# Decoder layer on eight cores: the causal mask of the own units' key scores, written by TensorE instead of applied by GpSimd

### What is the reference?

```python
scores = jnp.einsum('bqhd,bkhd->bhqk', q, k) * scale
causal = jnp.tril(jnp.ones((t, t), dtype=bool))
scores = jnp.where(causal, scores, jnp.asarray(-jnp.inf, scores.dtype))
probs = jax.nn.softmax(scores, axis=-1)
ctx = jnp.einsum('bhqk,bkhd->bqhd', probs, v).reshape(b, t, d)
...
x = _layernorm(x + _L0_attn_ref(x, ...))
x = _layernorm(x + _L0_xattn_ref(x, ctx_1024, ...))
x = _layernorm(x + _L0_ffn_ref(x, ...))
```

### What does the change do?

GpSimd's select of each own unit's diagonal chunk is gone, with its semaphore. In its place TensorE writes the mask into the key bank (`put_key_mask`, one matmul of 512 columns in bfloat16 that starts the accumulation), and the key scores are added on top (`start=False`). `values` now waits for the exponentials alone. The orders of TensorE, ScalarE, VectorE and GpSimd are rewritten. On TensorE the values of own units stand earlier, `own_values` comes before and `cross_values` behind the scores by query of units 2 and 4, and each key mask stands ahead of its key scores, in some places several steps ahead. Behind the own units the steps of the cross units and the experts change places by a few positions, with the same steps on each side; these orders are cut below.

```diff
@@ -210,7 +210,7 @@
         max_set, max_turned = sem("max_set"), sem("max_turned")
         q_spread_done, max_moved = sem("q_spread_done"), [sem(f"max_moved_{n}") for n in range(MAX_QUEUES)]
         zero_set = sem("zero_set")
-        scored_by_key, exp_done, masked, pv_done = sem("scored_by_key"), sem("exp_done"), sem("masked"), sem("pv_done")
+        scored_by_key, exp_done, pv_done = sem("scored_by_key"), sem("exp_done"), sem("pv_done")
         u_read, u_turned = sem("u_read"), sem("u_turned")
         den_done, u_divided = sem("den_done"), sem("u_divided")
         ctx_turned, ctx_read = sem("ctx_turned"), sem("ctx_read")
@@ -348,17 +348,6 @@
                                    ALU.mult).then_inc(x_normed, 1)
                 whole = x_normed, m + 1
 
-            def causal(u):
-
-                nonlocal whole
-                after_spreads()
-                n = u.chunk0
-                pool.wait_ge(exp_done, n + 1)
-                blocks = probs[:, n % PROB_BUFS, :].rearrange("p (b g q) -> p b g q", g=G, q=ROW)
-                pool.affine_select(out=blocks, in_=blocks, compare_op=ALU.is_ge, fill=0.0, base=0,
-                                   pattern=[[ROW, P // ROW], [0, G], [1, ROW]], channel_multiplier=-1).then_inc(masked, 1)
-                whole = masked, u.n + 1
-
             def order_w_q():
 
                 nonlocal whole
@@ -385,16 +374,8 @@
             spread_own(1)
             spread_own(2)
             spread_own(3)
-            causal(own[0])
-            causal(own[1])
-            causal(own[2])
+            inv_std(0)
             order_w_q()
-            causal(own[3])
-            causal(own[4])
-            causal(own[5])
-            inv_std(0)
-            causal(own[6])
-            causal(own[7])
             spread_cross(cross[0])
             spread_cross(cross[1])
             spread_cross(cross[2])
@@ -458,19 +439,29 @@
                               skip_group_check=True)
                 last.then_inc(score_full, 1)
 
-            def scores_by_key(u, c):
-
-                s = u.chunk0 + c
-                if c == 0:
-                    pe.wait_ge(max_moved[u.n % MAX_QUEUES], 16 * (u.n // MAX_QUEUES + 1))
+            def put_key_mask(u):
+
+                s = u.chunk0
                 if LAST_KEYED[s] >= 0:
                     pe.wait_ge(exp_done, LAST_KEYED[s] + 1)
                 if s == 0:
                     pe.wait_ge(q_stacked, len(BATCHES))
                 if s == 1:
                     pe.wait_ge(k_stacked, len(BATCHES))
+                queries = ident16[:, :].rearrange("p (b q) -> p b q", q=ROW)[:, :, None, :].broadcast_to([P, P // ROW, G, ROW])
+                mm(ps_key[:, KEY_BANK[s], :].rearrange("p (b g q) -> p b g q", g=G, q=ROW), mask16[:, :], queries,
+                   start=True, stop=False)
+
+            def scores_by_key(u, c):
+
+                s = u.chunk0 + c
+                if c == 0:
+                    pe.wait_ge(max_moved[u.n % MAX_QUEUES], 16 * (u.n // MAX_QUEUES + 1))
+                masked = not u.cross and c == 0
+                if LAST_KEYED[s] >= 0 and not masked:
+                    pe.wait_ge(exp_done, LAST_KEYED[s] + 1)
                 mm(ps_key[:, KEY_BANK[s], :], (k_cross if u.cross else k_own)[:, u.j, u.order[c] * P:(u.order[c] + 1) * P],
-                   q_spread[:, u.t, u.j, :], start=True, stop=True)\
+                   q_spread[:, u.t, u.j, :], start=not masked, stop=True)\
                     .then_inc(scored_by_key, 1)
 
             def values(u, c):
@@ -485,10 +476,7 @@
                     if u.n == OWN_UNITS:
                         pe.wait_ge(vc_read, 1)
                 v, s = v_cross if u.cross else v_own, u.chunk0 + c
-                if u.cross or c:
-                    pe.wait_ge(exp_done, s + 1)
-                else:
-                    pe.wait_ge(masked, u.n + 1)
+                pe.wait_ge(exp_done, s + 1)
                 by_head = probs[:, s % PROB_BUFS, :].rearrange("p (b g q) -> p g b q", g=G, q=ROW)
                 for g in range(G):
                     last = mm(ps_u[head_rows(g), 0:P], v[:, u.order[c], G * u.j + g, :], by_head[:, g],
@@ -641,63 +629,71 @@
             scores_by_query(own[1])
             cross_keys()
             put_mask(own[2])
+            own_values()
             scores_by_query(own[2])
-            own_values()
+            put_key_mask(own[0])
             scores_by_key(own[0], 0)
             put_mask(own[3])
             scores_by_query(own[3])
-            cross_values()
+            values(own[0], 0)
+            put_key_mask(own[1])
+            scores_by_key(own[1], 0)
             put_mask(own[4])
             scores_by_query(own[4])
-            scores_by_key(own[1], 0)
-            values(own[0], 0)
+            cross_values()
+            put_key_mask(own[2])
             scores_by_key(own[2], 0)
             put_mask(own[5])
             scores_by_query(own[5])
             values(own[1], 0)
-            turn_outputs(own[0])
+            put_key_mask(own[3])
             scores_by_key(own[3], 0)
             values(own[2], 0)
             put_mask(own[6])
             scores_by_query(own[6])
-            scores_by_key(own[4], 0)
             values(own[3], 0)
-            scores_by_key(own[4], 1)
+            turn_outputs(own[0])
+            put_key_mask(own[4])
             turn_outputs(own[1])
             turn_outputs(own[2])
             turn_outputs(own[3])
+            scores_by_key(own[4], 0)
             put_mask(own[7])
             scores_by_query(own[7])
+            turn_ctx(0)
+            scores_by_key(own[4], 1)
+            put_key_mask(own[5])
             scores_by_key(own[5], 0)
-            turn_ctx(0)
             project_out(0)
+            values(own[4], 0)
             scores_by_key(own[5], 1)
-            values(own[4], 0)
+            put_key_mask(own[6])
+            scores_by_key(own[6], 0)
             values(own[4], 1)
-            scores_by_key(own[6], 0)
             scores_by_key(own[6], 1)
+            put_key_mask(own[7])
+            turn_x(0)
+            scores_by_key(own[7], 0)
+            scores_by_key(own[7], 1)
+            project_q_cross(0, 0)
+            project_q_cross(0, 1)
             values(own[5], 0)
             values(own[5], 1)
-            turn_x(0)
-            project_q_cross(0, 0)
-            project_q_cross(0, 1)
-            scores_by_key(own[7], 0)
-            scores_by_key(own[7], 1)
             scores_by_query(cross[0])
             values(own[6], 0)
             values(own[6], 1)
+            turn_outputs(own[4])
+            turn_outputs(own[5])
             values(own[7], 0)
             values(own[7], 1)
-            turn_outputs(own[4])
-            turn_outputs(own[5])
             turn_outputs(own[6])
             turn_outputs(own[7])
             scores_by_query(cross[1])
             turn_ctx(1)
             fill(cross[0], 1)
             fill(cross[0], 2)
+            project_out(1)
             fill(cross[0], 2)
-            project_out(1)
             scores_by_key(cross[0], 0)
             scores_by_key(cross[0], 1)
             scores_by_query(cross[2])
...
@@ -930,34 +926,34 @@
             round_q(0)
             round_k(0)
             round_k(1)
+            gather_w_k()
             round_q(1)
             round_q(2)
-            gather_w_k()
             round_k(2)
             round_cross_k()
             own_values_by_key()
             exps(own[0], 0)
             exps(own[1], 0)
-            cross_values_by_key()
             copy_outputs(own[0])
             exps(own[2], 0)
             copy_outputs(own[1])
+            cross_values_by_key()
             exps(own[3], 0)
             copy_outputs(own[2])
             copy_outputs(own[3])
             exps(own[4], 0)
+            copy_ctx(0)
             exps(own[4], 1)
-            copy_ctx(0)
             exps(own[5], 0)
             exps(own[5], 1)
-            copy_outputs(own[4])
             exps(own[6], 0)
             exps(own[6], 1)
             copy_x(0)
-            copy_outputs(own[5])
+            exps(own[7], 0)
+            copy_outputs(own[4])
             round_q_cross(0, 0)
             round_q_cross(0, 1)
-            exps(own[7], 0)
+            copy_outputs(own[5])
             exps(own[7], 1)
             copy_outputs(own[6])
             copy_outputs(own[7])
...
@@ -1213,8 +1209,8 @@
             own, cross = UNITS[:OWN_UNITS], UNITS[OWN_UNITS:]
             stack_q(0)
             stack_k(0)
+            maxima(own[0])
             stack_k(1)
-            maxima(own[0])
             stack_q(1)
             stack_q(2)
             maxima(own[1])
...
```

More of the change, by code:

```diff
@@ L708, in _ @@
             values(cross[0], 2)
-            values(cross[0], 3)
+            turn_x(1)
             scores_by_key(cross[1], 0)
             scores_by_key(cross[1], 1)
-            turn_x(1)
             scores_by_query(cross[3])
+            values(cross[0], 3)
             scores_by_key(cross[1], 2)
```

(125 more changed lines are left out.)

### Where does the old version spend its time?

The page is one execution under the profiler, slowest core; times in us unless marked ns, Lnnn a source line. Parts: engine busy times, 40 slices in busy tenths (PEclk is TensorE's granted clock), DMA queues, the critical chain, the costliest instruction groups (busy, mean ns, idle before and its releaser), DMA issues.

```text
span 80.8 us, 2086 instructions; the slowest of 8 cores (79.4 to 80.8 us)
## 1 busy us (share of the span) xinstructions
PE 71.1 (88%) x721; PEld 48.4 (60%) x721; DVE 57.7 (71%) x133; ACT 46.2 (57%) x112; POOL 32.9 (41%) x81
## 2 busy tenths in 40 slices
PE   3999997988889797889999979999999999999800
PEld 1325755844555554644657454675699999999700
DVE  5972987876677169999597895996019894877760
ACT  1405373357277682165969757988985514978100
POOL 7895778867635427778007671002000020002020
PEclk9999999999999999999999999999999999999999
DMA  1889500064004310053240531300000000000001
GB/s 18 239 112 346 213 1 1 0 253 148 1 1 131 96 38 8 5 115 95 59 124 12 110 118 51 114 9 1 0 8 0 0 0 0 0 8 0 4 29 32
DMA packets 3593, 5.05 MB, mean 62 GB/s; under 512 B 992, under 2 KB 1504, under 8 KB 3584
## 3 DMA queue, kind: packets, MB, share of 16 engines
q1 hardware_dynamic: 3392, 4.84, 20.9%
q10 hardware_dynamic: 192, 0.08, 0.4%
HBM read 3.71 MB, written 0.13 MB: 48 GB/s over the span
## 4 chain that ended last, share of the span: by engine, by line
issue 38%; DVE 24%; PE 19%; POOL 8%; ACT 3%; DMA 2%; POOLq 1%; SPq 1%; ACTq 0%
DVE neg_max L1081 15%; PE ps_score L427 4%; PE ps_score L457 3%; POOL q_spread L338 3%; POOL rstd L309 3%; PE ps_key L472 3%; PE ps_key L574 2%; DMA q_spread<-max_rows 2%; POOL probs L358 2%; DVE q_cross L1058 2%; ACT probs L833 2%; ACT q_hi L826 1%; PE ps_x L565 1%; DVE max_rows L1076 1%; PE ps_u L494 1%
## 5 line engine op out<-in xcount | busy, mean ns | idle before, releaser
L1081 DVE TENSOR_REDUCE neg_max<-ps_score 128x4 fp32r<-128x2048 f32 (+2 forms) x16 | 26.0, 1626 | 5.6 <-PE ps_score L457 5.4
L833 ACT ACTIVATE probs<-ps_key 128x512 f32<-128x512 f32 x44 | 24.6, 596 | 7.0 <-PE ps_key L472 6.3
L309 POOL TENSOR_TENSOR rstd<-var_eps,minus_half 128x1 f32<-128x1 f32 x6 | 3.3, 552 | 27.9 <-DVE var_eps L1103 27.7
L472 PE MATMUL ps_key<-q_spread,k_cross 128*128 128x512 f32 x32 | 12.7, 460 | 0.5 <-DMA q_spread<-max_rows 0.5
L338 POOL TENSOR_SCALAR q_spread<-q_cross 32x128 fp32r<-32x128 f32 x32 | 9.3, 291 | 7.4 <-issue 3.9
L494 PE MATMUL ps_u<-probs,v_cross 128*32 128x128 f32 x256 | 9.9, 278 | 0.1
L604 PE MATMUL ps_score<-x2T,w 128*128 128x128 f32 x64 | 8.6, 276 | 0.0
L358 POOL TENSOR_SCALAR_AFFINE_SELECT probs<-probs 128x512 f32<-128x512 f32 x8 | 5.8, 727 | 6.6 <-ACT probs L833 6.5
L494 PEld LDWEIGHTS ps_u<-probs,v_cross 128*32 128x32 f32 x256 | 6.1, 109 | 3.6 <-issue 1.9
L604 PEld LDWEIGHTS ps_score<-x2T,w 128*128 128x128 f32 x64 | 7.9, 192 | 0.0
L472 PEld LDWEIGHTS ps_key<-q_spread,k_cross 128*128 128x128 f32 x32 | 5.4, 187 | 4.0 <-ACT probs L833 1.4
(11 more groups left out here) (126 smaller groups left out, 111.8 us busy)
## 6 DMA issues: line engine op xcount, KB each, us to landing
w<-w_dram SPq DMA_DIRECT2D x8, 256.0 KB, 3.7
k_cross<-kc_hi SPq DMA_DIRECT2D x2, 256.0 KB, 2.5
cross_pack<-cross_pack_dram SPq DMA_DIRECT2D x1, 384.0 KB, 6.4
x_pack<-x_pack_dram SPq DMA_DIRECT2D x1, 256.0 KB, 3.5
ctxT_in<-ctx_dram SPq DMA_DIRECT2D x1, 256.0 KB, 5.5
w_k_cross<-w_k_cross_dram SPq DMA_DIRECT2D x1, 256.0 KB, 5.9
k_cross<-ones SPq DMA_DIRECT2D x1, 256.0 KB, 4.8
q_spread<-max_rows SPq DMA_DIRECT2D x16, 2.0 KB, 1.7
```

The lines of the kernel that those rows point to most:

```text
L472: mm(ps_key[:, KEY_BANK[s], :], (k_cross if u.cross else k_own)[:, u.j, u.order[c] * P:(u.order[c] + 1) * P], q_spread[:, u.t, u.j, :], st ...
L833: nc.scalar.activation(probs[:, s % PROB_BUFS, :], ps_key[:, KEY_BANK[s], :], ACT.Exp, scale=SCALE)\
L1081: v.tensor_reduce(out=neg_max[:, u.n, 0:ROW:MAX_STEP], in_=ps_score[:, :, 0:u.keys], axis=AX.X, op=ALU.max, negate=True).then_inc(max_read, 1)
```

### How fast was the old version?

| | before |
|---|---|
| median of 3 runs | 82.47 us (82.26 to 83.42) |
| profiled execution, own time | 82.73 us |
| its span, slowest core (all: 79.4 to 80.8) | 80.8 us |
| TensorE busy | 71.1 us (88%) |
| VectorE busy | 57.7 us (71%) |
| ScalarE busy | 46.2 us (57%) |
| GpSimd busy | 32.9 us (41%) |
| causal selects on GpSimd | 8, 5.8 us busy, mean 727 ns, first at 16.3, last at 29.9 us |
| granted TensorE clock | 1.0 of full speed in every window |

### What was expected?

No engine was full around the change; a chain of waits between VectorE and TensorE bound it, with TensorE busy throughout from about 50 us. Terms -0.5 -0.2 +0.2 -0.3 = -0.8 us gave 81.7 us, range 80.5 to 82.9.

### What happened to the run time?

New time over old: 1.0231, so slower.

| | before | after |
|---|---|---|
| median of 4 runs | 82.83 us (82.26 to 83.42) | 84.50 us (84.37 to 85.47) |
| ratio after/before | | 1.0231, 95% interval 1.017 to 1.0293 |
| span of the profiled execution, slowest core | 80.8 us (core 5) | 82.3 us (core 4) |
| spans of all cores | 79.4 to 80.8 us | 80.6 to 82.3 us |
| TensorE busy | 71.1 us | 73.4 us |

The kernel became slower, by 1.9 us by the ratio; whether it is over 2% the interval leaves open.

A forecast was written before the change was run, and what follows sets the result against it.

The forecast's parts named there:

- The masks: Eight added mask matmuls on TensorE, 0.26 us each, 2.1 us in all; 0.2 us of it put on the path.
- The selects: Own unit 3's GpSimd select leaves the chain of waits, so division and next maxima come earlier: 0.5 us faster.
- Filling the projection's 0.41 us of issue time with key scores: Key scores fill the issue time before the queries' projection on TensorE: perhaps 0.2 us faster.
- The later orders: New orders behind 30 us, valued by TensorE's remaining idle time before 50 us: 0.3 us faster.
- The other side: Masks between maxima and next scores delay each own unit by part of 0.26 us, new orders give nothing: 83.2 us.

### Why was the prediction wrong?

I predicted 81.7 us, 0.8 us faster than the 82.47 us then known; measured were 84.50 us, a ratio of 1.0231, or 1.9 us slower.

**Main cause, 0.9 of the 1.9 us.** The prediction put what moves up on GpSimd when the selects leave its list at nothing. The new orders made VectorE's first normalisation run beside a pass of GpSimd. In the kernel before, GpSimd reordered the cross query weights between two selects, at 19.72 us; in the changed one it does so directly behind the inverse standard deviation, which is just when VectorE normalises. The normalisation took 1.12 us instead of 0.35 on every core, and the cross queries, and with them the cross stage, wait for it; on four cores, the slowest among them, a late DMA held TensorE longer still and hid it in the profiled execution (below). With the cross queries' projection ahead of the last own key scores in both, moving that one pass of GpSimd ahead took the kernel from 1.0168 (1.0128 to 1.0209) to 1.0058 (1.001 to 1.0106) of before. In the changed kernel itself the same move was worth 0.74 us up to the first cross maxima on four cores; its effect on the time was not settled. The Trainium skill, page "SBUF — State Buffer", section "Who interferes with whom", says that VectorE's two-port modes, which `tensor_scalar` can enter, and GpSimd hold a shared port pair in turn, and that the one that issues second waits for the whole instruction of the first. By that rule the trace agrees: GpSimd's pass started at 24.95 us and ended at 26.05, VectorE's, started at 25.01, ended at 26.13.

**The masks, put at 0.2 us on the path.** Mis-sized in the orders of before. With the mask alone changed and all orders kept, the kernel took 1.0205 of before, and with neither select nor mask 1.0009, so eight masks cost 1.6 us there by the ratios, and 0.6 us by the mean of eight cores in one execution each. I had set their work against TensorE's idle time. But the own stage grew from 14.00 to 15.21 us. Up to unit 6 that is 0.23 us, where masks stand between the maxima on VectorE and the next scores on TensorE. The rest comes ahead of unit 7, where TensorE, beside one more mask, waited 0.25 to 0.82 us on every core for the maxima row of unit 4, which landed in 3.37 to 3.91 us instead of 1.89 to 2.00. Why it was late is open. In the changed kernel the new own orders win this back (14.07 us); the own orders without masks were not run.

**The selects, put at 0.5 us.** The mechanism was right, the size somewhat too large: the maxima of unit 7 start 0.34 us sooner against the first ones. Removing the selects in the old orders gave 0.41 us at that point (14.41 to 14.00), yet nothing at the end (1.0009). An earlier start did not pass through: in that run TensorE idled more in the cross stage (22.94 us for cross 0 to cross 7, 21.07 busy, against 22.36 and 20.91). On the five cores where the maxima row of the fourth cross unit took 3.3 to 4.2 us to land that stretch took 22.98 to 23.63 us, on the three others, with 2.2 to 2.7 us, 22.27 to 22.51. That the row is the reason was not tried.

**Filling the projection's 0.41 us of issue time with key scores, 0.2 us.** This step fails in the trace. The key scores waited for their maxima row, which on the slowest core took 3.67 us to land, and the projection stood behind them: on four of eight cores it started 1.04 to 1.66 us behind the normalisation's end, against 0.80 before. How much of the median that cost is not shown; with the projection put first alone the kernel took 84.27 us, 1.0168 of before, with an interval that overlaps. The 0.5 us between the two ratios stay open.

**The later orders, put at 0.3 us faster.** No gain is shown, and the sign points the other way. I had valued them by idle time without reading the order. With GpSimd's pass and the projection moved as above, and the order of before restored from cross unit 1 on, the kernel went from 1.0058 to 1.0001, with intervals that overlap, and the stretch from cross 0 to the end from 51.21 to 50.75 us.

**The other side.** The way to slower that I named, masks between the maxima and the next scores, is real but small, 0.23 us up to unit 6 with the mask alone changed, and it is not how the changed kernel became slow. Its 0.34 us gain at own 7 speaks against it. I had followed the new order of TensorE and not GpSimd's, where two lines decided. Even freed of both delays and of the later order the change ends at 1.0001 of before. It takes 5.8 us of selects from GpSimd, which had time to spare, and gives 1.2 us of work to TensorE. What it gains up to own 7 is gone at cross 0: with both delays removed that stretch took 6.86 us against 6.53, as unit 5's values and two key scores both stand between the projection and the cross scores.

### What carries over to other kernels?

When a step leaves an engine's list, look at what moves up beside what: a pass that was harmless between two selects can meet the one VectorE instruction that everything waits for. Work that slides into a stretch where the busiest engine never rests is paid in full: 17 matmuls more there took 0.92 us on the core looked at, for 0.46 us saved ahead of it. A step that waits for a DMA holds up everything behind it in its engine's list, and a row that mostly lands in 1.6 to 2 us can take 3.7 us; but moving the step is no gain by itself, as it stands in the way of something else in its new place.

### What did the runs show of the hardware?

- A 128x128 fp32 `tensor_scalar` on VectorE took 0.35 us alone and 1.12 us when it started 0.06 us behind a 1.10 us GpSimd pass over 128x512 fp32. The reductions of VectorE from PSUM did not mind: 2.29 us each, also while GpSimd spread the cross queries.
- A 128x512 mask matmul in bfloat16 directly ahead of a key score added 0.15 us to TensorE's busy time, less than the 0.26 us that a second key score adds. In the orders of before eight of them lengthened the kernel by 1.6 us by the ratios, a late DMA row included.
- A row of 2 KB took 3.67 us to land, where the median of its kind was 1.7 us. The DMA queue had been given a 256 KB weight piece 1.5 us earlier; that this was the reason was not tried. In the kernel with the mask alone changed one such row took 3.37 to 3.91 us on all eight cores, against 1.89 to 2.00 for the same row without the masks.
- On one core TensorE's granted clock fell to the lower level after 2 us in which it was busy for 1.11 us. It cost that core 1.4 us up to the first cross maxima, against the cores at full clock.
